# Graph and slice-attention layers: fp32 biases copied into the PSUM banks by ScalarE instead of three-row bias products

**Profile.** The page is one execution under the profiler, slowest core; times in us unless marked ns, Lnnn a source line. Parts: engine busy times, 40 slices in busy tenths (PEclk is TensorE's granted clock), DMA queues, the critical chain, the costliest instruction groups (busy, mean ns, idle before and its releaser), DMA issues.

```text
span 5322.3 us, 95055 instructions
## 1 busy us (share of the span) xinstructions
PE 3964.0 (74%) x18399; PEld 2841.5 (53%) x18403; DVE 2575.4 (48%) x8120; ACT 1641.2 (31%) x3949; POOL 3342.4 (63%) x3577
## 2 busy tenths in 40 slices
PE   5999677777777777776999777777776666666688
PEld 3444555556655555555557544455554444444577
DVE  7888656666656666665884322222221111111655
ACT  0222122222200000000223444455544444444364
POOL 0111777777777777776101577777777777777666
PEclk8999889889989989998999888989888888887599
DMA  2343555555555555554224433333333333333456
GB/s 92 147 148 142 164 139 139 141 142 141 143 152 159 157 162 159 163 152 127 75 70 142 140 112 111 112 114 112 113 111 113 113 114 112 113 112 105 139 145 104
DMA packets 386690, 685.08 MB, mean 129 GB/s; under 512 B 95162, under 2 KB 261656, under 8 KB 379624
## 3 DMA queue, kind: packets, MB, share of 16 engines
q0 software_dynamic: 165984, 436.07, 29.3%
q10 hardware_dynamic: 135244, 125.67, 8.1%
q1 hardware_dynamic: 85372, 122.29, 7.4%
HBM read 559.47 MB, written 124.51 MB: 129 GB/s over the span
## 4 chain that ended last, share of the span: by engine, by line
POOL 48%; issue 26%; PE 16%; DMA 5%; DVE 3%; ACT 1%; POOLq 1%; ACTq 0%; SPq 0%; DVEq 0%
POOL arena L717 46%; PE bank L2130 7%; DMA arena<-y_table,arena 3%; PE bank L2348 2%; PE bank L2491 1%; POOL xn_by_expert L967 1%; PE bank L2298 1%; PE bank L2500 1%; PE bank L2041 1%; PE bank L2289 1%; PE bank L2360 1%; PE bank L2109 1%; DMA out_x<-arena 0%; ACT arena L1040 0%; POOLq L712 0%
## 5 line engine op out<-in xcount | busy, mean ns | idle before, releaser
L2147 PE MATMUL bank<-arena 128*128 x7040 | 2065.3, 446 | 1083.6 <-SPq L538 885.5
L2147 PEld LDWEIGHTS bank<-arena 128*128 128x128 f32 x7040 | 1489.1, 220 | 1543.1 <-issue 1320.2
L717 POOL DMA_INDIRECT arena<-y_table,arena x1564 | 1494.7, 956 | 483.7 <-issue 462.6
L717 POOL DMA_INDIRECT arena<-z_table,arena x1564 | 1479.0, 946 | 483.5 <-issue 473.1
L1515 DVE TENSOR_TENSOR acc<-acc,bank 128x256 f32 x880 | 368.3, 418 | 1214.7 <-PE bank L2147 1198.2
L1208 ACT ACTIVATE arena<-iota,dl_t 128x128 f32<-128x128 f32 x1768 | 558.6, 387 | 272.8 <-PE bank L2416 266.2
L1559 DVE TENSOR_SCALAR arena<-iota,dl_t,arena 128x128 f32<-128x128 f32 x1764 | 497.5, 359 | 61.0 <-DVE arena L1554 33.3
L1212 ACT ACTIVATE arena<-arena,ones 128x512 f32<-128x512 f32 x442 | 318.9, 722 | 311.1 <-PE bank L2147 273.3
L2130 PE MATMUL bank<-arena 128*128 128x512 f32 x784 | 383.6, 612 | 32.1 <-ACT arena L1040 30.3
L927 POOL TENSOR_TENSOR arena<-arena,mhalf 128x1 f32<-128x1 f32 x49 | 27.2, 555 | 467.3 <-DVE arena L1443 467.3
L1530 DVE TENSOR_SCALAR arena<-arena,node_at 128x512 bf16<-128x512 uint16 x443 | 167.1, 377 | 308.7 <-DMA arena<-dst_rows 298.4
(11 more groups left out here) (406 smaller groups left out, 5100.2 us busy)
## 6 DMA issues: line engine op xcount, KB each, us to landing
arena<-dst_rows ACTq DMA_DIRECT2D x444, 128.0 KB
y_table<-arena SPq DMA_DIRECT2D x49, 1024.0 KB, 4.2
arena<-xn_t ACTq DMA_DIRECT2D x196, 128.0 KB
arena<-y_table,arena POOLq DMA_INDIRECT x1564
arena<-z_table,arena POOLq DMA_INDIRECT x1564
arena<-xn_by_expert SPq DMA_DIRECT2D x112, 130.5 KB, 2.4
xn_t<-arena ACTq DMA_DIRECT2D x98, 128.0 KB
slice_weights_t<-arena ACTq DMA_DIRECT2D x49, 256.0 KB
```

Of the source, the lines that this page charges most:

```text
L717: pool.indirect_dma_start(out=ring[:, at_:at_ + C], out_offset=None, in_=table, in_offset=bass.IndirectOffsetOnAxis(ap=idx_s[:, k:k + 1], ...
L2147: last = mm(bank[h % 2][:, 0:C], lhs[:, j, :], rows_, start=j == 0, stop=j == GRP - 1)
```

**Old kernel.**

| what | value |
|---|---|
| median time | 5320.34 us |
| profiled execution, its own time | 5324.13 us, span 5322.3 us |
| busy over the span | TensorE 74%, VectorE 48%, ScalarE 31%, GpSimd 63% |
| 2600 to 2700 us (pass 1, steady) | TensorE 100.00 us, VectorE 92.23, ScalarE 33.03, GpSimd 11.52; granted clock 1.00 |
| 2810 to 2967 us (pass 2) | TensorE 156.16 us, VectorE 76.24, ScalarE 54.91, GpSimd 26.34; granted clock 0.98; DMA 158 GB/s |
| logits of pass 1, L2298 | 196 products, first 2540.7, last 2766.4 us |
| output of pass 2, L2348 | 392 products, first 2810.9, last 2967.7 us |

**Computes.**

```python
x_mid = (x @ W_x + b_x).reshape(B, N, H, D).transpose(0, 2, 1, 3)
temp = jnp.clip(temperature, 0.1, 5.0)
slice_weights = jax.nn.softmax((x_mid @ W_slice + b_slice) / temp, axis=-1)
slice_norm = slice_weights.sum(axis=2)
slice_token = jnp.einsum('bhnc,bhng->bhgc', fx_mid, slice_weights)
...
out_x = jnp.einsum('bhgc,bhng->bhnc', out_slice, slice_weights)
out_x = out_x.transpose(0, 2, 1, 3).reshape(B, N, INNER)
return out_x @ W_out + b_out
```

**Change tried.** ScalarE copies the bias (fp32, now replicated over 128 partitions) into the PSUM bank of a tile two tiles ahead, and the tile's products add to it with `start=False`. The two banks of each pass are opened once, by an fp32 product whose result the copy overwrites. The bias products of both passes, the splits and the narrow tiles for them are gone. ScalarE gets two copies ahead of each pass and one for each tile: 128x512 in pass 1, after the exponential, and 128x256 in pass 2, before the scaled copy. Two semaphore steps (`f1_seed`, `f2_seed`) tell TensorE of the copies.

```diff
--- before.py
+++ after.py
@@ -99,8 +99,8 @@
                 "n0_y_mm0 n0_y_mm1 n0_y_mm2 n0_y_mm3",
                 "m1_k_mm m1_v_mm m1_red m1_low m1_gap m1_old m1_ekt_mm m1_ek m1_v m1_ctx_mm m1_root m1_ga m1_gate m1_hg m1_hg_t m1_hgt m2_xb m2_g_mm m2_sig m2_pr m2_prt_mm m2_prt m2_f_mm m2_out",
                 "f1_x1 f1_st f1_ag f1_var f1_rstd f1_xn f1_t f1_xnt f1_l_mm f1_mx f1_lg f1_ex f1_sm f1_rs f1_sw "
-                "f1_swt_mm f1_swt f1_u_mm",
-                "f2_o_mm f2_x2 f2_st f2_ag f2_var f2_rstd f2_xn f2_t f2_xnt f2_z_mm f2_z f2_keep",
+                "f1_swt_mm f1_swt f1_u_mm f1_seed",
+                "f2_o_mm f2_x2 f2_st f2_ag f2_var f2_rstd f2_xn f2_t f2_xnt f2_z_mm f2_z f2_keep f2_seed",
                 "kv_k_mm kv_v_mm kv_sqk kv_sqv kv_v kv_ss kv_v1 kv_pv kv_root kv_inv kv_n1 kv_n2 kv_n3 kv_krs kv_kn "
                 "kv_dots_mm kq_mm kq_add",
                 "c_st c_ag c_x4 c_x4_t c_x4t c_r_mm c_r c_var c_rstd c_small"):
@@ -133,8 +133,8 @@
                 ("free", [("g0_free", G - LAG), ("g1_free", G - LAG)]),
                 ("idx_0", [("g0_idx0", 16 * ((TW // (RS * GRP) + 1) // 2)), ("g1_idx0", 0)]),
                 ("idx_1", [("g0_idx1", 16 * (TW // (RS * GRP) // 2)), ("g1_idx1", 0)]),
-                ("once_0", [("fs_u", 4), ("d_bd", 1)]),
-                ("once_1", [("fs_ut_mm", KC), ("d_t1_mm", 4)]),
+                ("once_0", [("f1_opened", 2), ("fs_u", 4), ("d_bd", 1)]),
+                ("once_1", [("fs_ut_mm", KC), ("f2_opened", 2), ("d_t1_mm", 4)]),
                 ("once_2", [("fs_ut", KC), ("d_t1", 4)]),
                 ("once_3", [("fs_tok_mm", 1), ("d_f_mm", KC)]),
                 ("once_4", [("fs_tok", 4), ("w_comb", KC)]),
@@ -350,11 +350,11 @@
         bg2 = ar.take(C, FP32, 1)
         bdc = ar.take(KC * P).rearrange("p (k n) -> p k n", k=KC)
         cden = ar.take(KC)
-        bslice8 = ar.take(512, FP32, 3)
+        bslice8 = ar.take(512)
         bx_c = ar.take(4)
         temp_c = ar.take(8, FP32, 1)
         bfx_b = ar.take(512)
-        bout_r = ar.take(C, FP32, 3)
+        bout_b = ar.take(C)
         assert ar.at <= KC * R * C
         ar = Arena(after_weights0)
         m_xnt = ar.take(C)
@@ -387,13 +387,10 @@
 
         ar = Arena(KC * R * C)
         w_log = ar.take(KC * 512).rearrange("p (k n) -> p k n", k=KC)
-        b_log = ar.take(512, FP32, 3)
-        b_log3 = ar.take(512, BF16, 3)
-        bx3 = ar.take(12).rearrange("p (j n) -> p j n", j=4)
+        b_log = ar.take(512)
+        bx_w = ar.take(4 * P).rearrange("p (j n) -> p j n", j=4)
         rtemp_r = ar.take(8, FP32, 1)
         rtemp_b = ar.take(8)
-        bout3 = ar.take(C, BF16, 3)
-        part3 = ar.take(512, BF16, 3)
         f_m = ar.take(4 * C).rearrange("p (j n) -> p j n", j=4)
         f_u = ar.take(4 * 257).rearrange("p (j n) -> p j n", j=4)
         f_ut = ar.take(KC * 512).rearrange("p (k n) -> p k n", k=KC)
@@ -796,7 +793,7 @@
                            (bx_c, ffn_bx),
                            (temp_c, ffn_temp),
                            (bfx_b, ffn_bfx.partition_broadcast(P)),
-                           (bout_r, ffn_bout.partition_broadcast(3)),
+                           (bout_b, ffn_bout.partition_broadcast(P)),
                            (w_neigh, gnn1_wneigh_t.rearrange("(k p) n -> p k n", p=P))]:
                 sp.dma_start(d_, s_).then_inc(sem("w_ffn_in"), 16)
             sp.wait_ge(*upto("bd_zeroed", 4))
@@ -804,7 +801,7 @@
                 for b_ in range(2):
                     sp.dma_start(d_[64 * b_:64 * b_ + 64, 64 * b_:64 * b_ + 64], s_).then_inc(sem("w_ffn_in"), 16)
             for h in range(8):
-                sp.dma_start(bslice8[:, 64 * h:64 * h + 64], ffn_bslice.partition_broadcast(3)).then_inc(sem("w_ffn_in"), 16)
+                sp.dma_start(bslice8[:, 64 * h:64 * h + 64], ffn_bslice.partition_broadcast(P)).then_inc(sem("w_ffn_in"), 16)
             pass_on(sp, "g0")
             if phase_end(sp):
                 return
@@ -1148,6 +1145,9 @@
             if phase_end(act):
                 return
 
+            act.wait_ge(*upto("f1_opened", 2))
+            for s in range(2):
+                act.activation(bank[1 + s][:, :], b_log, ACT.Copy).then_inc(sem("f1_seed"), 1)
             for _, (tb, sb_, nb), (t_, s_, n_), (td, sd, nd) in deep():
                 if td is not None:
                     act.wait_ge(*upto("f1_swt_mm", td + 1))
@@ -1164,6 +1164,8 @@
                     if due(t_ - 1):
                         act.wait_ge(*upto("f1_sw", t_ - 1))
                     act.activation(a_ex[s_], a_lg[s_], ACT.Exp).then_inc(sem("f1_ex"), 1)
+                    if t_ + 2 < NT:
+                        act.activation(bank[1 + s_][:, :], b_log, ACT.Copy).then_inc(sem("f1_seed"), 1)
                 if td is not None:
                     act.wait_ge(*upto("f1_swt", td + 1))
                     act.dma_start(tile(swt_d, td), a_swt[sd]).then_inc(sem(f"f1_swt_out{sd}"), 16)
@@ -1177,6 +1179,9 @@
             if phase_end(act):
                 return
 
+            act.wait_ge(*upto("f2_opened", 2))
+            for s in range(2):
+                act.activation(bank[s][:, 0:C], bout_b, ACT.Copy).then_inc(sem("f2_seed"), 1)
             for (t, s, n), (tb, sb_, nb), (t_, s_, n_) in stepped():
                 if tb is not None:
                     act.wait_ge(*upto("f2_t", tb + 1))
@@ -1193,6 +1198,8 @@
                     act.activation(k_z[s_], bank[3][:, 0:C], ACT.Copy).then_inc(sem("f2_z"), 1)
                 if t is not None:
                     act.wait_ge(*upto("f2_x2", t + 1))
+                    if t + 2 < NT:
+                        act.activation(bank[s][:, 0:C], bout_b, ACT.Copy).then_inc(sem("f2_seed"), 1)
                     act.activation(acc[:, t, :], k_x2[s], ACT.Copy, scale=degm[:, t:t + 1]).then_inc(sem("f2_keep"), 1)
             for s in range(2):
                 act.wait_ge(*upto(f"f2_xnt_out{s}", 16 * (NT // 2 + 1 - s)))
@@ -1681,7 +1688,7 @@
                 return dve.tensor_copy(dst_, v)
 
             dve.wait_ge(*upto("w_ffn_in", 16 * 24))
-            dve.tensor_copy(bx3, bx_c.unsqueeze(2).broadcast_to([P, 4, 3])).then_inc(sem("rtemp"), 1)
+            dve.tensor_copy(bx_w, bx_c.unsqueeze(2).broadcast_to([P, 4, P])).then_inc(sem("rtemp"), 1)
             chain(dve.tensor_scalar(rtemp_r, temp_c, 0.1, 5.0, ALU.max, ALU.min))
             dve.reciprocal(rtemp_r, rtemp_r).then_inc(sem("rtemp"), 1)
             dve.wait_ge(*upto("rtemp", 2))
@@ -1689,10 +1696,8 @@
             chain(dve.tensor_copy(rtemp_b, bank[2][:, 0:8]))
             for k in range(KC):
                 dve.tensor_tensor(heads(w_log[:, k, :]), heads(bank[k][:, :]), rtemp_b.unsqueeze(2).broadcast_to([P, 8, 64]), ALU.mult).then_inc(sem("w_log"), 1)
-            chain(dve.tensor_tensor(b_log, bank[3][0:3, :], bslice8, ALU.add))
-            chain(dve.tensor_tensor(heads(b_log), heads(b_log), rtemp_b[0:3, :].unsqueeze(2).broadcast_to([3, 8, 64]), ALU.mult))
-            split3(b_log3, b_log, part3).then_inc(sem("w_log"), 1)
-            split3(bout3, bout_r, part3[:, 0:C]).then_inc(sem("w_log"), 1)
+            chain(dve.tensor_tensor(b_log, bank[3][:, :], bslice8, ALU.add))
+            dve.tensor_tensor(heads(b_log), heads(b_log), rtemp_b.unsqueeze(2).broadcast_to([P, 8, 64]), ALU.mult).then_inc(sem("w_log"), 1)
             for (t, s, n), (tb, sb_, nb), (t_, s_, n_), _ in deep():
                 if tb is not None:
                     dve.wait_ge(*upto("f1_rstd", tb + 1))
@@ -2265,9 +2270,11 @@
                 last.then_inc(sem("wl_mm"), 1)
             mm(bank[2][:, 0:8], ones[0:1, :], rtemp_r, start=True, stop=True).then_inc(sem("wl_mm"), 1)
             for j in range(4):
-                last = mm(bank[3][0:3, P * j:P * j + P], bx3[:, j, :], wsl_bd, start=True, stop=True)
+                last = mm(bank[3][:, P * j:P * j + P], bx_w[:, j, :], wsl_bd, start=True, stop=True)
             last.then_inc(sem("wl_mm"), 1)
-            pe.wait_ge(*upto("w_log", 4))
+            pe.wait_ge(*upto("w_log", 3))
+            for s in range(2):
+                mm(bank[1 + s][:, :], ones[:, :], b_log, start=True, stop=True).then_inc(sem("f1_opened"), 1)
             pe.wait_ge(*upto("a_ones", 4))
 
             for _, (t, s, n), _, (t_, s_, n_) in deep():
@@ -2292,10 +2299,10 @@
                 if t is not None:
                     if due(t - 1):
                         pe.wait_ge(*upto("f1_lg", t - 1))
-                    mm(bank[1 + s][:, :], ones_b[0:3, :], b_log3, start=True, stop=False)
+                    pe.wait_ge(*upto("f1_seed", t + 1))
                     pe.wait_ge(*upto("f1_xnt", t + 1))
                     for k in range(KC):
-                        last = mm(bank[1 + s][:, :], a_xnt[s][:, P * k:P * k + P], w_log[:, k, :], start=False, stop=k == KC - 1)
+                        last = mm(bank[1 + s][:, :], a_xnt[s][:, P * k:P * k + P], w_log[:, k, :], start=False, stop=k == KC - 1, skip_group_check=True)
```

(6 more changed lines are left out.)

**Predicted.** The prediction took TensorE, busy without a break in each pass, as the bound. Pass 2 (10), pass 1 (3.5) and the start of pass 1 (3.3) sum to 17 us off 5320.3, so 5303.5 us, range 5296 to 5311 us.

**Effect.** New time over old: 0.9951, so close to no change.

The changed kernel took 5296.01 us (median of five runs, 5292.69 to 5298.08) against 5320.34 us (median of five, 5318.52 to 5322.96); the ratio is 0.9951, with a 95% interval of 0.9940 to 0.9962. It is 24 us faster, where 17 were forecast. The median stands at the very edge of the range of 5296 to 5311 us, and by the ratio (0.9951 x 5320.34 = 5294 us) the time lies outside it.

A forecast was written before the change was run, and what follows sets the result against it.

The forecast's parts named there:

- what the passes save comes off the end: Both passes: they lie between barriers, with GpSimd's gathers before and after, so their saving shortens the whole kernel.
- the bias product of pass 2 holds the stream for 0.21 us, 49 of them are 10 us: Pass 2, TensorE: the bias product takes 0.21 us a tile, 10.3 us for 49; forecast minus 10 us.
- the normalization is ready 0.3 us ahead of its transposes, so the step can shrink by 0.21 us: Pass 2: the tile's normalization is ready some 0.3 us early, so the step of about 3.22 us can lose 0.21 us.
- pass 1 gets 0.07 us a tile, as VectorE's own order needs about 4.55 us: Pass 1: VectorE needs about 4.55 of the 4.62 us step, which limits the saving to 0.07 us a tile, minus 3.5 us.
- The other bound: Pass 1: a ring through TensorE and VectorE takes two steps, so at most half comes back, 0.15 us a tile.
- the start of pass 1 gives 3.3 us: Start of pass 1: splits holding VectorE for 4.6 us go, opening products and copies take back some 1.3; minus 3.3 us.
- The opening: Start of pass 1: two opening products in fp32 and two copies by ScalarE take back some 1.3 us.
- the opening of pass 2 hides behind the first load: Start of pass 2: its opening is hidden behind the first load; no term in the sum.
- ScalarE's copies fall on the ring of each tile, 23 us slower: Both passes: copies of 0.60 and 0.38 us replace 0.31 and 0.21 on the ring, adding 23 us, 5343 us; slower: chance 0.03.

**Why the kernel got faster, and by more than the forecast.**

**The main cause.** In each tile of the two passes a bias product over three rows stood between products over 128 rows, and TensorE loaded no weights ahead across either of its borders. So it cost 0.37 us a tile over pass 2 (a step of 3.19 us against 2.82; 3.22 against 2.82 in the steps shown), of which only 0.1 us was the product. The change has no such product. Taking both bias products out of the kernel before, with nothing in their place, gave steps of 4.55 and 2.81 us in the two passes, beside 4.54 and 2.82 with the change (and 5296.8 us beside 5296.01, in part by chance, as that pass 1 began earlier); and keeping the bf16 product but spreading it over 128 rows brought the step of pass 2 from 3.19 to 2.93 us and the time down by 12 us (5309.9 against 5322.1), at the same type, the same columns and the same waits.

The cost can be read in the timeline of the kernel before, pass 2 (L2346 is the bias product, L2348 the output, L2041 the transposes, L2360 the products with the next layer's matrix):

```profile
2871.48 0.73 PEld L2360 LDWEIGHTS bank<-arena 128*128 128x128 f32 x4
...
2871.59 1.03 PE L2360 MATMUL bank<-arena 128*128 128x256 f32 x4
...
2872.55 0.09 PEld L2346 LDWEIGHTS bank<-arena,ones_b 3*128 3x128 bf16 x1 [0.33 <-issue]
...
2872.76 1.59 PEld L2348 LDWEIGHTS bank<-arena 128*128 128x128 f32 x8
...
2874.59 0.38 PE L2041 MATMUL bank<-ident,arena 128*128 128x128 f32 x2
```

The load for L2360 begins 0.11 us before its product. The load for the three-row product begins with the product, at 2872.55, and so does the first load for L2348, at 2872.76. The distances between starts of products, from L2360 to the bias product to L2348 to L2041, are 0.96, 0.21 and 1.83 us here. In the changed kernel the two that are left are 0.86 (2863.14 to 2864.00) and 1.73 us (2861.19 to 2862.92). So in this step the product took 0.21 us in its own place, 0.10 in the group ahead of it and 0.10 in the group behind.

**How the sum came out.** Forecast were 16.8 us, and the two profiled executions differ by 26.0: pass 2 gave 7.9 more than forecast, the steps of pass 1 1.2 more, the start of pass 1 2.1 less, 2.3 came from before pass 1, and 0.1 was lost elsewhere. That the shortfall at the start and the gain before the pass cancel is luck.

**Step "what the passes save comes off the end": right.** After pass 1's first maximum everything outside the steps of the passes moved by 0.1 us in all.

**Step "the bias product of pass 2 holds the stream for 0.21 us, 49 of them are 10 us": wrong, and the largest miss.** It measured the distance from the start of the bias product to the start of the next and took the neighbours' times as given. The distance between two starts is what a product costs only where its neighbours keep the times that they have without it. The step went from 3.19 to 2.82 us, 17.9 us in 48 steps instead of 10. So the term was mis-sized: 0.21 us a tile was forecast and 0.37 measured. What was missing stood in the two groups beside the product, and the sign of it was in the trace of the kernel before: loads that begin with their products, and 0.33 us marked "issue".

The Trainium skill, in TensorE: Matmul & The Clock Gate, section "LDWEIGHTS (loading the stationary operand)", says that a load costs by its columns and not by its rows. By duration this case nearly agrees: 0.091 us for three rows in bf16, 0.098 for 128. Its section "Architectural detail: the array is 16× 32×32, not 1× 128×128" says that the queue can pull weight loads ahead of products under way. The trace shows this for neighbours of 128 rows (0.21 us ahead), and not at a border between 128 rows and one or three, where the load began with its product.

**Step "the normalization is ready 0.3 us ahead of its transposes, so the step can shrink by 0.21 us": right, and the room was just enough for 0.4.** In the kernel before the normalized tile was ready at 2874.07 us and the load for its transposes began at 2874.38. The waits of the changed kernel between 2810 and 2940 us (total us, times, longest):

```profile
DVE arena L1787 <- PE bank L2357: 14.5, 43, 0.7
PEld bank L2046 <- DVE arena L1781: 9.0, 43, 0.6
```

L1787 is VectorE's addition of the output, L1781 its normalization, L2357 the output's products, L2046 the transposes. In 43 steps the load for the transposes now waits for the normalization, 0.2 us each, but the products themselves follow each other: transposes to the next matrix 0.22, its products 0.86, the output 1.73, together 2.81 us, and a product waited for the normalization once in this stretch. The ring through VectorE and GpSimd and TensorE's own order now end together.

**Step "pass 1 gets 0.07 us a tile, as VectorE's own order needs about 4.55 us": the mechanism right, the size a little low.** The step was 4.64 us rather than 4.62 and became 4.54, 4.7 us in all instead of 3.5. That it stopped there although TensorE saved about 0.5 us a tile (0.31 of the product and 0.10 in each group beside it) shows the limit: between 2560 and 2740 us the load for the transposes waited for VectorE 39 times, 1.0 us in a typical step instead of 0.5 to 0.8, and with neither bias product nor copy the step was 4.55 us. VectorE's maximum began 0.32 us behind the start of its instruction before, where it had been 0.47 us in the kernel before (one step of each), and so VectorE's instructions followed each other without a gap for TensorE. The other bound, that at most half of the saving comes back through the ring, did not come to bear.

**Step "the start of pass 1 gives 3.3 us": in the trace 1.2, of which the change's own part is 2.7 to 2.8.** From the set of the ones column on GpSimd, the first mark of the pass, to the first maximum it was 19.3 us before and 18.1 after. But the folding of the weights at its very start ran at another clock in the two profiles (first line before, second line after):

```profile
L2264 PE MATMUL bank<-arena x16: 275/275/348, 2525.9 to 2527.7; 128*128 128x128 f32 x16
```

```profile
L2269 PE MATMUL bank<-arena x16: 275/421/550, 2523.9 to 2527.2; 128*128 128x128 f32 x16
```

The starts of its products span 1.8 us in one and 3.3 in the other; the granted clock was 1.00 from 2526 to 2528 us before and 0.50 from 2524 to 2526 us after. This isn't the change's doing: in two kernels whose start of pass 1 is that of the kernel before (one without the bias products, one with a one-row fp32 product in pass 2) the fold took 3.3 and 3.2 us too, and the first maximum came after 20.8 and 20.9 us. Against those the change saved 2.7 to 2.8 us.

The rest of the way goes by as forecast, nearly. The splits were worth 4.7 us: VectorE's normalization of the first tile began 7.45 us behind the start of its last instruction on `b_log` before the change (2531.46 to 2538.91) and 2.72 us behind it after (2531.05 to 2533.77). The opening took back 1.6 us rather than 1.3: from the end of that tile's normalization to its maximum it was 5.2 us before and 6.8 after, as the opening products let the transposes start only at 2535.38 and the copies ended at 2536.80. And the bias of `x`, now spread over 128 columns instead of three, takes VectorE 0.43 us instead of 0.17 ahead of the fold, which the forecast left out.

**Step "the opening of pass 2 hides behind the first load": right.** ScalarE's copies ended at 2802.40 us, and the first product of the output waited until 2802.95 for the load of the slice weights. From the last maximum of pass 1 to the first addition of pass 2 it was 47.7 us before and 47.9 after.

**The rival "ScalarE's copies fall on the ring of each tile, 23 us slower" did not come about.** ScalarE was busy for 43.8 us of 100 in pass 1 instead of 33.0, and for 68.3 us of 132 in pass 2 (2810 to 2942 us) instead of 45.6. The steps are equal with and without the copies to 0.01 us, so the copies stayed off what sets them.

**What was not forecast and isn't the change's.** Pass 1 began 2.3 us earlier in the profile after. In the stage before it the change touches only the loads of two biases, which now fill 128 partitions instead of three. In the four kernels of the experiments, which leave that stage as it was, pass 1 began between 2521.3 and 2527.5 us, so a difference of 2.3 us shows nothing of the change.

**What to carry to other kernels.**

Size a small product among large ones by what it does to its neighbours: compare the distance between the starts of the groups on either side with the same groups elsewhere, and look whether their weight loads begin ahead of their products or with them. If a bias must go through TensorE, rows of zeros up to 128 made it cost 0.11 us instead of 0.37 a tile here. An idle engine's copy into PSUM, two tiles ahead, cost nothing; but once one engine is relieved, the next one's order sets the step, so the saving of each pass has to be capped by that.

**What the runs showed of the hardware.**

- A product over one or three rows next to products over 128 rows had its weight load exposed, and the load of the next product with it, in bf16 and in fp32. In pass 2 the step was 3.19 us with three rows and 2.93 with 128, for the same columns and type. Between two three-row products the second load began 0.11 us ahead of its product, which speaks for the change in the number of rows, and not the small number, as what exposes it; both products had the same weights, so this is one case and no proof. Whether a product of, say, 64 rows behaves like three or like 128 was not tried.
- What a border cost in pass 2, with its neighbours at 128 rows: 0.10 us in the group ahead, 0.10 before the next group, and 0.10 in the first record of that group, which took 0.48 us instead of 0.38. An exposed fp32 load (184 ns) added another 0.10 us to the small product itself, an exposed bf16 load (91 ns) next to nothing.
- A change between bf16 and fp32 alone exposed nothing: with 128 rows the bf16 product held the stream for 0.10 us between fp32 ones.
- The changed kernel's products add to what ScalarE wrote into a bank that a product had opened before; the copies of 128x512 and 128x256 in fp32 took 0.58 and 0.38 us.
- The same 16 products at the start of a pass, after the same work, spanned 1.8 us in some profiles and 3.2 to 3.3 in others, by the clock that was granted there (1.00 in the kernel before, 0.50 in the first 2 us of the changed one): an uncertainty of 1.5 us that no change of the code made.
